# Mixer layer norm: five of seven variance chunks as column tiles, with the deviations spread through DRAM

### What is the reference?

```python
t = _to_tokens(x)                         # 32 x 3136 x 48
t = t + _L1_attn_ref(_ln_t(t), ...)       # linear, FFT over tokens, complex gate, inverse FFT, linear
t = t + _L1_ffn_ref(_ln_t(t), ...)        # fp8-quantised linear, relu, linear

def _ln_t(v, eps=1e-05):
    m = jnp.mean(v, axis=-1, keepdims=True)
    s = jnp.var(v, axis=-1, keepdims=True)
    return (v - m) / jnp.sqrt(s + eps)
```

### What does the change do?

The mixer's norm handles chunks 0 and 1, and 2 to 4, as groups: each chunk's variance product writes a 32-partition column tile (two useful rows, one per image), one Ln and one Exp serve the group, the rows are stored to DRAM and read back broadcast over 48 partitions per image into the buffer that held the squares. Chunks 5 and 6 and the whole FFN norm keep the 128-row form. The squares and the deviations share a ring of five buffers. The centred chunks of "A" use five PSUM banks and its variances one. The order of the stage is rewritten; the FFN norm's order among the other work stays.

```diff
-LAG = 2
+LN_G = {"F": [(n,) for n in range(NCH)], "A": [(0, 1), (2, 3, 4), (5,), (6,)]}
+SV = 5
-BESIDE_LN = [[("t", n) for n in T_LATE[:1]], [("t", n) for n in T_LATE[1:]]] + [[("z", n)] for n in range(NZ)] + [[]]
+P3 = [[("t", 5), ("c", 0), ("c", 1)], [("t", 6), ("c", 2), ("v", 0), ("c", 3)], [("z", 0), ("c", 4), ("v", 1)],
+      [("z", 1)], [("z", 2)], [("z", 3), ("c", 5)], [("z", 4), ("c", 6), ("v", 2)], [("z", 5), ("v", 3)]]
+P3_DVE = [("z", 0), ("z", 1), ("z", 2), ("n", 0), ("n", 1), ("z", 3), ("z", 4), ("n", 2), ("n", 3), ("n", 4), ("z", 5),
+          ("n", 5), ("n", 6)]
...
+    rs_dram = nc.dram_tensor("rstd_bounce", [2, 3, 2, CH], f32, kind="Internal").ap()
...
-            sq = sb("squares", [128, LAG + 1, CH], at=part)
-            ve = sb("var_rstd", [128, 2, CH], at=part)
+            sv = sb("squares_rstd", [128, SV, CH], at=part)
+            rs = sb("rstd_rows", [96, 2, CH], at=part)
...
+                def spread(ln, i):          # on SyncE, after the round's loads and stores
+                    for g, chunks in enumerate(LN_G[ln]):
+                        if len(chunks) > 1:
+                            sp.wait_ge(rs_s[ln].sem, rs_s[ln].done(i, g))
+                            for at in range(len(chunks)):
+                                sp.dma_start(rs_dram[g % 2, at], rs[32 * at:32 * at + 2, g % 2, :]).then_inc(row_s, 16)
+                                stored[0] += 16
+                            sp.wait_ge(row_s, stored[0])
+                            first = chunks[0] % SV
+                            for b in range(2):
+                                sp.dma_start(sv[64 * b:64 * b + C, first:first + len(chunks), :],
+                                             rs_dram[g % 2, 0:len(chunks), b, :].unsqueeze(0)
+                                             .to_broadcast([C, len(chunks), CH])).then_inc(bc_s[g % 2], 16)
...
-                    nc.scalar.activation(ve[:, n % 2, :], bank_of["var" + ln, n][:, 0:CH], ACT.Ln, bias=c("lneps"))\
+                    buf = rs[rows, g % 2, :] if len(chunks) > 1 else sv[:, chunks[0] % SV, :]
+                    nc.scalar.activation(buf, bank_of["var" + ln, g][rows, 0:CH], ACT.Ln, bias=c("lneps", rows))\
                         .then_inc(ve_s[ln].sem, 1)
...
-                    mm(bank_of["var" + ln, n][:, 0:CH], c("avg"), sq[:, n % (LAG + 1), :]).then_inc(vr_ps[ln].sem, 1)
+                    for at, k in enumerate(LN_G[ln][n]):
+                        ins = mm(bank_of["var" + ln, n][32 * at:32 * at + 32, 0:CH], c("avgrow"), sv[:, k % SV, :]) \
+                            if len(LN_G[ln][n]) > 1 else \
+                            mm(bank_of["var" + ln, n][:, 0:CH], c("avg"), sv[:, k % SV, :])
+                    ins.then_inc(vr_ps[ln].sem, 1)
...
-                    dve.wait_ge(rs_s[which].sem, rs_s[which].done(i, n))
-                    src, r = bank_of["xc" + which, n][:, 0:CH], ve[:, n % 2, :]
+                    g = UNIT_OF[which][n]
+                    if len(LN_G[which][g]) > 1:
+                        dve.wait_ge(bc_s[g % 2], spread_done(which, i, g))
+                    else:
+                        dve.wait_ge(rs_s[which].sem, rs_s[which].done(i, g))
+                    src, r = bank_of["xc" + which, n][:, 0:CH], sv[:, n % SV, :]
```

More of the change, by code:

```diff
@@ L62 @@
 A_D = len(A_T) - 4
-LAG = 2
+LN_G = {"F": [(n,) for n in range(NCH)], "A": [(0, 1), (2, 3, 4), (5,), (6,)]}
+UNIT_OF = {ln: {n: g for g, chunks in enumerate(units) for n in chunks} for ln, units in LN_G.items()}
+SPREADS = {ln: [sum(len(chunks) > 1 for chunks in units[e::2]) for e in range(2)] for ln, units in LN_G.items()}
+SV = 5
 T_LAST = {n: min(2 * n + 1, NX - 1) for n in range(NT)}
@@ L66 @@
 T_LATE = [n for n in range(NT) if T_LAST[n] + 3 >= NX]
-BESIDE_LN = [[("t", n) for n in T_LATE[:1]], [("t", n) for n in T_LATE[1:]]] + [[("z", n)] for n in range(NZ)] + [[]]
+P1 = [("c", 0), ("x", 1), ("c", 1), ("x", 2), ("c", 2), ("x", 3), ("v", 0), ("c", 3), ("x", 4), ("v", 1), ("t", 0),
+      ("c", 4), ("x", 5), ("v", 2), ("c", 5), ("x", 6), ("v", 3), ("t", 1), ("c", 6), ("v", 4), ("v", 5), ("v", 6)]
+P1_DVE = [("x", 1), ("x", 2), ("x", 3), ("n", 0), ("x", 4), ("n", 1), ("x", 5), ("n", 2), ("x", 6), ("n", 3),
+          ("n", 4), ("n", 5), ("n", 6)]
+P3 = [[("t", 5), ("c", 0), ("c", 1)], [("t", 6), ("c", 2), ("v", 0), ("c", 3)], [("z", 0), ("c", 4), ("v", 1)],
+      [("z", 1)], [("z", 2)], [("z", 3), ("c", 5)], [("z", 4), ("c", 6), ("v", 2)], [("z", 5), ("v", 3)]]
+P3_DVE = [("z", 0), ("z", 1), ("z", 2), ("n", 0), ("n", 1), ("z", 3), ("z", 4), ("n", 2), ("n", 3), ("n", 4), ("z", 5),
+          ("n", 5), ("n", 6)]
 W_COLS = dict(wq=64, wk=64, wv=96, wp=64, w1=256, w2=192, proj_b=1, g1=1, b1=1, g2=1, b2=1, mlp_b2=1, rd=1, idg=1, rb=1, ib=1,
@@ L72 @@
 P_COLS = dict(wa1=192, wa2=C, fw1=128 * HB, fw2=128 * HB, a1g=MH, a1b=MH, a1m=MH, a1v=MH, a2g=C, a2v=C)
-C_COLS = dict(cen=128, avg=128, pair=128, ident=128, ones=32, qmask=2, kmask=2, f1=2 * NQ, i1=2 * NJ,
+C_COLS = dict(cen=128, avg=128, avgrow=32, pair=128, ident=128, ones=32, qmask=2, kmask=2, f1=2 * NQ, i1=2 * NJ,
               padone=1, lneps=1)
@@ L263, in build @@
         sq_s = {ln: step(f"squares_ready{ln}", NCH, 1) for ln in "AF"}
-        vr_ps = {ln: step(f"variance_product{ln}", NCH, 1) for ln in "AF"}
-        ve_s = {ln: step(f"variance_ready{ln}", NCH, 1) for ln in "AF"}
-        rs_s = {ln: step(f"rstd_ready{ln}", NCH, 1) for ln in "AF"}
+        vr_ps = {ln: step(f"variance_product{ln}", len(LN_G[ln]), 1) for ln in "AF"}
+        ve_s = {ln: step(f"variance_ready{ln}", len(LN_G[ln]), 1) for ln in "AF"}
+        rs_s = {ln: step(f"rstd_ready{ln}", len(LN_G[ln]), 1) for ln in "AF"}
+        row_s = sem("rstd_rows_stored")
+        bc_s = [sem(f"rstd_spread{e}") for e in range(2)]
         ln_s = {ln: step(f"layernorm_ready{ln}", NCH, 1) for ln in "AF"}
@@ L753, in layernorm_tiles, with last_norm, spread_done @@
             def layernorm_tiles(ln, stream):
[L754 to L758, removed]
+                for g, chunks in enumerate(LN_G[ln]):
+                    for n in chunks:
+                        side.append(("xc" + ln, n, ln_s[ln], n, stream, n % (4 if ln == "F" else 5)))
+                    side.append(("var" + ln, g, ve_s[ln], g, stream, 4 + g % 2 if ln == "F" else 5))
+            def last_norm(ln, i):
+                if ln == "F":
+                    return ("A", i + 1) if i + 1 < PAIRS else ("F", i - 1)
+                return ("F", i - 2) if i > 1 else ("A", i - 1 if i else None)
+            def spread_done(ln, i, g):
+                lots = {"A": (i, max(i - 1, 0)), "F": (min(i + 2, PAIRS), i)}[ln]
+                return 32 * (lots[0] * SPREADS["A"][g % 2] + lots[1] * SPREADS["F"][g % 2] + g // 2 + 1)
             side = []
@@ L780, in build @@
                 mid += [("t", n, t_s, n) for n in T_AFTER[m]]
-            for tiles in BESIDE_LN:
-                mid += [(kind, m, t_s if kind == "t" else z_s, m) for kind, m in tiles]
+            for kind, m in [tile for tiles in P3 for tile in tiles if tile[0] in "tz"]:
+                mid += [(kind, m, t_s if kind == "t" else z_s, m)]
             mid = [tile + ("mid", n % 2) for n, tile in enumerate(mid)]
@@ L817, in store @@
                             .then_inc(out_st[k % 2], 16)
+                stored = [0]
+                def spread(ln, i):
+                    for g, chunks in enumerate(LN_G[ln]):
+                        if len(chunks) > 1:
[9 more added lines that the diff above has]
+                                             .to_broadcast([C, len(chunks), CH])).then_inc(bc_s[g % 2], 16)
                 def body(f, m, t):
@@ L822, in body @@
                             load(f, k)
+                    if t is not None:
+                        spread("F", t)
                     for k in range(NCH):
@@ L827, in body @@
                             load(f, k + XR)
+                    if f is not None:
+                        spread("A", f)
                 sp.wait_ge(s_init3, 1)
@@ L867, in square, with rstd @@
                     act.wait_ge(xc_ps[ln].sem, xc_ps[ln].done(i, n))
[L868 to L875, removed]
-                    nc.scalar.activation(ve[:, n % 2, :], bank_of["var" + ln, n][:, 0:CH], ACT.Ln, bias=c("lneps"))\
+                    if n >= SV:
+                        act.wait_ge(ln_s[ln].sem, ln_s[ln].done(i, n - SV))
+                    else:
+                        other, rnd = last_norm(ln, i)
+                        if rnd is not None:
+                            act.wait_ge(ln_s[other].sem, ln_s[other].done(rnd))
+                    nc.scalar.activation(sv[:, n % SV, :], bank_of["xc" + ln, n][:, 0:CH], ACT.Square,
+                                         bias=c("padone")).then_inc(sq_s[ln].sem, 1)
+                def rstd(ln, i, g):
+                    chunks = LN_G[ln][g]
+                    rows = slice(0, 32 * len(chunks)) if len(chunks) > 1 else slice(0, 128)
```

(62 more changed lines are left out.)

### What did one profiled run look like?

How to read it: one execution, slowest core, us unless ns; L and a number is a source line. 1 busy time by engine, 2 the same in 40 slices (tenths; PEclk the granted TensorE clock), 3 DMA queues, 4 the chain that set the end, 5 groups by cost and what they waited for, 6 DMA issues and landing times.

```text
span 3080.2 us, 133553 instructions
## 1 busy us (share of the span) xinstructions
PE 2695.5 (88%) x56874; PEld 1872.1 (61%) x56874; DVE 1940.2 (63%) x3440; ACT 2004.8 (65%) x4241; POOL 487.5 (16%) x624
## 2 busy tenths in 40 slices
PE   0089999999999788999999999999999999999986
PEld 0077777777777545665755756646657557466463
DVE  4578888888888724546556456465465564654655
ACT  0077777777777646657667577576576675775764
POOL 4022222222222200011011010010110110100102
PEclk9999999999999999999999999999999999999998
DMA  9822222222222110011010010010110100100001
GB/s 160 155 63 65 64 64 64 65 64 64 64 65 64 44 28 17 9 27 32 3 33 19 16 33 13 23 33 6 30 30 6 34 17 18 33 13 23 22 7 29
DMA packets 146423, 124.80 MB, mean 41 GB/s; under 512 B 106064, under 2 KB 139856, under 8 KB 144336
## 3 DMA queue, kind: packets, MB, share of 16 engines
q1 hardware_dynamic: 137648, 97.95, 14.8%
q0 software_dynamic: 8192, 19.28, 1.9%
q10 hardware_dynamic: 288, 3.24, 0.3%
HBM read 81.86 MB, written 38.54 MB: 39 GB/s over the span
## 4 chain that ended last, share of the span: by engine, by line
PE 39%; ACT 16%; DVE 6%; issue 4%; DVEq 0%; ACTq 0%; POOLq 0%; POOL 0%
PE bank L1003 39%; ACT var_rstd L876 3%; ACT gate_t L895 2%; ACT gate_u L899 2%; ACT gate_t L897 2%; ACT squares L868 2%; ACT gate_u L906 1%; ACT ffn_y L924 1%; DVE ffn_y L1267 1%; ACT mixer_out L916 1%; DVE ffn_hidden L1270 1%; DVE gate_t L1228 1%; ACT mixer_in L975 1%; ACT var_rstd L879 1%; DVE gate_u L1231 1%
## 5 line engine op out<-in xcount | busy, mean ns | idle before, releaser
L843 POOL TENSOR_TENSOR out_chunk<-tokens_tail,ffn_o 128x448 f32<-128x448 f32 x112 | 117.8, 1052 | 1766.8 <-DVE ffn_o L1275 1766.8
L653 DVE TENSOR_REDUCE max<-bank 113x16 f32<-113x784 f32 x256 | 248.3, 970 | 65.1 <-PE bank L567 65.1
L656 DVE TENSOR_TENSOR shifted<-bank,max 113x784 f32<-113x784 f32 x256 | 250.0, 976 | 32.8 <-DVE max L653 0.2
L1003 PE MATMUL bank<-xmid_chunk,weights 64*128 64x448 f32 (+1 forms) x672 | 230.8, 602 | 43.0 <-ACT ffn_o L929 17.3
L1003 PEld LDWEIGHTS bank<-forward_twiddles,dft 128*96 128x96 f32 x1600 | 198.9, 168 | 107.0 <-issue 58.1
L489 ACT ACTIVATE probsT<-bank 113x392 f32<-113x392 f32 x512 | 228.3, 506 | 54.4 <-PE bank L583 54.4
L1226 DVE SCALAR_TENSOR_TENSOR gate_u<-bank,minus_rd,gate_t 96x256 f32<-96x256 f32 (+1 forms) x208 | 97.6, 469 | 253.5 <-ACT gate_u L899 248.0
L1003 PE MATMUL bank<-forward_twiddles,dft 128*96 128x128 f32 x1600 | 220.9, 282 | 22.6 <-DVE gate_t L1228 13.6
L567 PE MATMUL bank<-k,q 64*49 64x98 f32 x8192 | 202.6, 247 | 27.1 <-issue 26.3
L868 ACT ACTIVATE squares<-bank 128x448 f32<-128x448 f32 x224 | 121.4, 542 | 158.6 <-PE bank L1003 158.6
L567 PEld LDWEIGHTS bank<-k,q 64*49 64x49 f32 x8192 | 180.0, 121 | 68.3 <-issue 68.3
(11 more groups left out here) (127 smaller groups left out, 5821.4 us busy)
## 6 DMA issues: line engine op xcount, KB each, us to landing
x_stats_in<-x_dram SPq DMA_DIRECT2D x32, 588.0 KB, 25.4
x_group<-x_dram SPq DMA_DIRECT2D x256, 73.5 KB, 2.6
x_residual<-x_dram SPq DMA_DIRECT2D x256, 73.5 KB, 1.9
x_mid<-x_mid_group POOLq DMA_DIRECT2D x256, 73.5 KB, 2.1
xmid_chunk<-x_mid SPq DMA_DIRECT2D x224, 84.0 KB, 2.1
out_dram<-out_chunk SPq DMA_DIRECT2D x224, 84.0 KB, 1.9
forward_twiddles<-twiddles_dram ACTq DMA_DIRECT2D x1, 1600.0 KB, 6.7
inverse_twiddles<-twiddles_dram ACTq DMA_DIRECT2D x1, 1568.0 KB, 10.7
```

Source lines behind the costliest of these rows:

```text
L653: nc.vector.tensor_reduce(top, src, AX.X, ALU.max).then_inc(mxs.sem, 1)
L656: nc.vector.tensor_tensor(p[PROW, b, :, :, :, 0:WT].rearrange("p r w s t -> p r (w s) t"), src, top.unsqueeze(3).to_broadcast([64 + WT, 2, ...
L843: nc.gpsimd.tensor_tensor(ob[:, k % 2, :], xb[:, tok], o16[:, k % 2, :], ALU.add)\
L1003: return nc.tensor.matmul(dst, lhs, rhs, start=start, stop=stop)
```

### How long did it take before?

| what | value |
|---|---|
| median of three executions | 3071.22 us (3069.41 to 3079.95) |
| the profiled execution | 3082.14 us, span 3080.2 us |
| granted TensorE clock, mean | 0.985 |
| TensorE matmul busy | 2695.5 us, 88% |
| ScalarE busy | 2004.8 us, 65% |
| VectorE busy | 1940.2 us, 63% |
| variance Ln (L876) / Exp (L879), 128x448 | 0.63 us / 0.58 us |
| most bytes in one of 40 slices of 1998 to 2125 us | 163 GB/s |

### What was expected?

The prediction took TensorE to bound the mixer norm before, the wait for tokens after. Gaining 1.3 us of 23.3, 20 us over 15 rounds, against about 6 us lost in the round without filler, it forecast 3057 us, range 3025 to 3105.

### Did it help?

Run time went up by 0.91%.

The changed kernel takes 3109.34 us (median of 8 executions, 3094.9 to 3117.77), the kernel before 3080.37 us beside it (8 executions, 3069.41 to 3087.99). The ratio is 1.0091, 95% interval 1.0066 to 1.0116: slower by 29 us, where 14 us less were forecast. The profiled execution has a span of 3105.8 us at a mean granted clock of 0.981, against 3080.2 us at 0.985.

The account below looks back on a forecast made before the run.

Parts of the forecast that it names:

- TensorE sheds 2.7 us of variance products: Mixer norm: seven variance products costing 6.3 us become four 0.9 us slots, saving 2.7 us, floor about 20.5 us.
- The latency of the round trip, not TensorE, ends the part: Mixer norm: the wait for the mixer's tokens, after grouped stores and reads, ends the stage, gaining 1.3 us of 23.3.
- The second read lands in 3.7 us: Mixer norm: the second set's 0.52 MB read starts at 12.6 us and is done at 16.3 us into the stage.
- The inverse product runs beside the last two normalisations, so that the part ends at 22.0 us: Mixer norm's end: three normalisations until 19.3 us, last idft copy until 20.0, last two normalisations until 22.0.
- The first round loses about 6 us: Mixer norm in the one round without the inverse transform as filler: a loss of about 6 us.
- The strongest way to the other side: Broadcast reads or queued second store take 2 to 3 us more per round, kernel about 3100 us; slower 0.32.

### Why was the prediction wrong?

The main cause of the loss lies in the part of a round that norms a pair for the mixer (23.27 us before, 24.11 after, with 22.0 forecast): VectorE waits for the broadcast bytes, 252 KB per image in the second read, and the last copy, the inverse product and the mixer's tokens stand behind it. With the full reads kept but not waited for, the kernel took 3066.92 us, ratio 0.9984 instead of 1.0091, though TensorE paused about as often; with the reads cut from 48 to 3 partitions per image it took 3061.96 us, ratio 0.9967. Nearly the same traffic added to the old kernel, with nobody waiting, gave 1.0013.

- **TensorE sheds 2.7 us of variance products.** It did, about: their busy time went from 6.3 to 3.8 us per round. With the reads cut down, the rounds without a pause took 21.3 to 21.5 us instead of 23.27.
- **The latency of the round trip, not TensorE, ends the part.** This held only in part. The chain up to the read was right: in a round that began at 2568.32 us the store of the second set was issued 10.9 us in (10.7 predicted) and the read 12.7 us in (12.6 predicted), and VectorE did wait for it. But in that round a slowed product of TensorE ended the part, and in the round from 2070.36 us the chain that ended last ran through two pauses of TensorE, of 1.11 and 2.05 us.
- **The second read lands in 3.7 us.** This is the step that failed first. VectorE started 4.95 us after the read was issued. The estimate took the rate of the fastest 3.2 us slice and the landing time of one 84 KB load; each of the two 252 KB reads took 4.0 us to land, and the second is issued 0.4 us after the first.
- **The inverse product runs beside the last two normalisations, so that the part ends at 22.0 us.** The last copy ended at 21.0 instead of 20.0 us, and the last normalisation at 22.8. TensorE had by the copy's end stood for 2.22 us, and its granted clock fell from 1.00 to 0.52: the inverse product took 2.96 us instead of 2.00, and the part ended at 23.97. The mixer's input product behind it took 11.34 us instead of 10.77. So in this round the late read cost 0.8 us and what followed the wait on TensorE 1.2 us; the prediction had no term for it.
- **Pauses without a releaser were not in the sum.** From 1210 to 2935 us they came to 30.3 us instead of 7.8, and what is new lies within or right behind the close runs of short products that the new order makes. While VectorE waits for the bytes they are mostly hidden (the part took 24.2 us in rounds with a pause, 23.8 in the others). With the bytes not waited for, it took 23.0 us with a pause and 21.4 without.
- **The FFN norm had no term either.** Its squares got the bias operand that the mixer's padding rows need, and each of its seven chunks passes through a chain of product, square, product, Ln, Exp and multiplication. With the operand taken from these squares the part fell from 22.37 to 21.69 us, its value before the change. Over 14 rounds that is about 10 us of 29. The kernel went to a ratio of 1.0063, which by itself is within the noise of 1.0091. The Trainium skill, in "ScalarE: Activation LUTs", section "What ACT_TABLE_LOAD costs", gives about 93 ns for each per-partition pointer operand of an activation; this trace agrees with 632 against 542 ns.
- **The first round loses about 6 us.** It lost 4.3 us.

In sum: 14 us of gain were forecast, 29 us of loss measured. Of the 43 us between them, (0.84 + 1.3) x 15 = 32 us are the mixer norm, 0.69 x 14 = 10 us the bias operand, 0.32 x 14 = 4 us the mixer's input product at the lower clock; the first round gives back 2. That makes 44, against 43. The strongest way to the other side, as the prediction put it, was a later read and about 3100 us. The read came later, but by 1.3 us and not 2 to 3; that 3100 lies near the measured time is in part luck, since the lower clock, the pauses and the FFN norm added the rest.

Why TensorE pauses is not shown by an experiment, but the traces narrow it down. It needs no traffic. In the last round of the kernel before, six idft2 tiles run with nothing between them, and TensorE pauses there too (timeline of TensorE, kernel before):

```profile
3021.52 4.00 PE L1003 MATMUL bank<-constants,mixer_out 128*25 128x64 f32 x188 [0.34 <-ACT mixer_out L916]
3026.27 2.23 PE L1003 MATMUL bank<-constants,mixer_out 128*25 128x64 f32 x127 [0.74 <-issue]
3030.23 1.22 PE L1003 MATMUL bank<-constants,mixer_out 128*25 128x64 f32 x69 [1.74 <-issue]
```

From 3023 to 3031 us only two packets moved there, both of an instruction queue. So the close run is enough, and the reads of 225 KB added to the old order, which has no such run in its mixer-norm part, gave no pause there. Traffic adds to the pauses: they came to 17.9 us with the reads cut down and to 26.9 to 30.3 with full reads.

The pauses go by the count of instructions, not by time. In five rounds in a row (from 1457.84 us on) the first pause comes after 187, 175, 163, 151 and 139 of the 190 records of the same run, 12 earlier each time. In all 8 rounds of the changed kernel with two pauses, 126 or 127 matmuls lie between them, with as many weight loads. And all 19 pauses in its 15 rounds end 1.2 to 1.7 us after a packet of the instruction queue landed. The Trainium skill, in "Runtime: NRT & Kernel Launch", section "Instruction fetch mechanics", says that an engine's sequencer fetches its instructions by DMA in blocks of 16 KiB, 256 instructions each. The trace agrees as to the size (3.80 MB in 232 packets on one instruction queue), and the distance of the pauses fits such a block. So late instructions are the likely cause; no run here changes how they are fetched, and this cause is argued, not shown.

### What carries over to other kernels?

A round trip through DRAM has to be priced with its bytes: here a read of 16 KB to each of two images was usable 2.1 us after its issue, the broadcast of 252 KB to each 5.0 us after, and what stood behind it in the order of an engine that does other work paid as well. Put the wait for such a read where nothing else queues behind it, or spread fewer bytes. Keep long runs of short products broken up by longer ones: with one idft2 tile per chunk TensorE never paused in the mixer-norm part, with the tiles closed up it did in 11 of 15 rounds. When a helper is shared by two stages, look at what an added operand costs the stage that did not need it.

### What did the runs show of the hardware that was not expected?

- A gap of 2.22 us on TensorE, up to 2589.40 us, was followed by a granted clock of 0.52 from 2590 to 2592 us and an inverse product half again as long (2.96 us instead of 2.00), while the engine was busy throughout.
- A per-partition bias on a 128x448 activation costs 0.09 us (632 against 542 ns), also when both forms stand in one kernel (630 against 541 ns).
- TensorE can pause for up to 2.1 us in the middle of a run of short products, with no releaser in the profile, also where only instruction packets moved (0.74 and 1.74 us in the last round of the kernel before). Two such pauses in a round lay 126 or 127 matmuls apart, whether 4.2 or 6.2 us passed between their starts; 225 KB reads beside the old order did not cause them.
- Column tiles overlap for long f32 products as well: ten records of a 128x32 weight tile with 448 columns, 551 ns each, took 1.9 us of busy time.
